# The convolution's three VectorE taps in the other direction, with the halo addition between the first and the second

## The chip, the cores and the metric

The kernel runs on one core of a Trainium2 chip. The metric is the device time of one execution in microseconds. A profile of one execution gives the start and the duration of every instruction on TensorE (PE), VectorE (DVE), ScalarE (ACT), GpSimd (POOL) and the DMA queue of SyncE (SP).

## The reference

One transformer block on 4 sequences of 1024 tokens with 256 features: a Mamba-2 layer, then a layer of 32 small experts. The change lies in the Mamba layer's causal convolution, which runs along the tokens of each sequence, channel by channel, with four taps:

```
xbc = zxbcdt[..., D_INNER:D_INNER + CONV_DIM]
y = zeros_like(x)
for k in range(4):                      # K - 1 = 3 tokens of zeros stand ahead of each sequence
    y = y + xp[:, k:k + S, :] * w[:, k]
xbc = silu(y + b)
```

So y at token t is w3·x[t] + w2·x[t-1] + w1·x[t-2] + w0·x[t-3] + b. The convolved x goes on into a chunked state-space scan (chunks of 128 tokens), a skip term D·x, a gate silu(z), a normalisation and the output projection.

## The kernel before

**Pieces, groups, tiles.** The 4096 tokens are worked through in 8 pieces of 512 (`SUP`, number `sc`): each sequence is an even piece, its first half, and an odd piece, its second half. Within a piece the 4096 channels of x go in 8 groups of 512 (`g`; over all pieces the groups are numbered `k` from 0 to 63), and a group is 4 tiles of 128 channels (`i` from 0 to 3), channels on partitions and 512 tokens along the row. A group's scan has 4 chunks (`c`), numbered `n = 4k + c` over the whole program.

**One tile's way.** PE computes the tile's x into the single PSUM bank `bp` (`x_tile`, L450 to L452: three passes of high and low halves). ACT reads it once for tap 3 and the bias, x_t = w3·bp + b (`tap`, L895), and signals `a_tap`. DVE then adds the other three taps in place, each a multiply-and-add from `bp` into `x_t` over the tokens from the shift on (`conv`, L1293), and each signals `d_cv`. PE may overwrite `bp` with the next tile only when the third has signalled. So x_tile(k, 1), (k, 2), (k, 3) and the first tile of z wait for the taps of the tile ahead.

**The halo.** In an odd piece the first three tokens also need the last three of the even piece ahead. The even piece saves them (`edge`, L894), POOL weighs them once per group (`edges`, signals `p_edge`), and DVE adds the result to the first three columns of `x_t` (L1288, 128 x 3 elements, `d_edge`).

**Around it.** Every engine's instructions run in the order in which they are written out. DVE's loop over k interleaves `conv` of a later group with the scan of the present one: `turned` (L1224, dt·x), `mixed` (L1234), `scaled_out` (L1245, decays the carried state's output in place in PSUM, signals `d_ys`), `state_sum` (L1262), `y_of` (L1273, the skip term, signals `d_v`), and, at some chunks, `slot`: the steps that prepare the next piece. PE's `chunk_out(n)` (L571) waits for `scaled_out(n)`. POOL's loop runs `gated` (L1667, z·y, after `y_of`), `scale_state` (L1641, after PE's L552), `decayed` (L1654), `add_square` (L1683), and the low halves of the weights, `low_z` (L1609, `wz_lo`) and `low_x` (L1603). The last odd piece has no next piece to prepare.

After the 8 pieces comes the expert layer, which the change does not touch.

Of the kernel before, what the change touches and what calls it, by code (L numbers as in the profile page):

```python
# [6 lines left out]
ALU = mybir.AluOpType  # L7
# [16 lines left out]
HALO = TAPS - 1  # L24
QB = SEQ // P
GT = 4
GH = GT * P // HD
NGRP = XT // GT
# [28 lines left out]
def adaln_mamba_moe(nc, x, w_in, conv_w, conv_b, a_row, d_col, dt_bias, norm_w, w_out, gate_t, wgu, wd, c_t, wmod,  # L57
                    ident, ident_bf, tril, neg_mask, head_sel, pair_sel, expert_sel, keep, out):
    ctx = ExitStack()
    with ctx:  # L60
        def sb(name, shape, dt=F32):
            return ctx.enter_context(nc.sbuf_tensor(name, shape, dt))
# [84 lines left out]
        edge_w = sb("edge_w", [P, XT, HALO])  # L147
# [917 lines left out]
        def _(v):  # L1065
# [211 lines left out]
            def conv(k, i, tap):  # L1277

                if not 0 <= k < NIT:
                    return  # L1280
                sc, g = divmod(k, NGRP)
                at = x_t[:, k % 2, i, :]
                if tap == 0:
                    v.wait_ge(a_tap, GT * k + i + 1)
                    if sc % 2 == 1:
                        if i == 0:
                            v.wait_ge(p_edge, k - NGRP * (sc + 1) // 2 + 1)
                        v.tensor_tensor(at[:, 0:HALO], at[:, 0:HALO], edge_w[:, GT * g + i, :], ALU.add).then_inc(d_edge, 1)  # L1288
                        v.wait_ge(d_edge, (k - NGRP * (sc + 1) // 2) * GT + i + 1)
                else:  # L1290
                    v.wait_ge(d_cv, HALO * (GT * k + i) + tap)
                shift = tap + 1
                v.scalar_tensor_tensor(out=at[:, shift:SUP], in0=bp[:, 0:SUP - shift], scalar=cw[:, GT * g + i, HALO - shift:HALO - shift + 1],  # L1293
                                       in1=at[:, shift:SUP], op0=ALU.mult, op1=ALU.add).then_inc(d_cv, 1)

            def slot(n):

                if n == -CH:
                    gate_rows(0)
                    gate_rows(1)  # L1300
                elif n in (1 - CH, 2 - CH):
                    gate_rows(n + CH + 1)
                if not 0 <= n < UNITS:
                    return
                sc, u = divmod(n, CH * NGRP)
                now = {0: ("st0", "st1"), 1: ("st2", "st3"), 2: ("ag0", "ve"), 5: ("xh0", "xh1"), 6: ("xh2", "xh3"),
# [3 lines left out]
                if u == 5 and sc > 0:  # L1310
                    mean_square(sc - 1)
                if u in now and sc + 1 < NSUP:
                    pro_at(sc + 1, *now[u])
                if u in (8, 9, 11, 14) and sc > 0:
                    normed(sc - 1, (8, 9, 11, 14).index(u))
# [11 lines left out]
            for k in range(-3, NIT + 1):  # L1327
                n = CH * k
                turned(n + 3)
                conv(k + 1, 2, 2)  # L1330
                y_of(n + 2)
                mixed(n + 3, 1)
                slot(n + 2)
                conv(k + 1, 3, 0)
                conv(k + 1, 3, 1)
                scaled_out(n + 3)
                slot(n + 3)
# [575 lines left out]
```

## Time and profile before

| | us |
|---|---|
| median of 3 runs | 3444.44 (3437.45 to 3446.56) |
| the profiled execution, its own time | 3445.87 |
| its span, first to last instruction | 3444.0 |
| DVE busy with the halo addition, 128 times | 67.7 |
| DVE busy with the three taps, 768 times | 573.2 |

The span is what the profile shows; the profiled execution took 1.87 us more around it. PE is busy for 3176.3 us of the span, DVE for 2456.6, ACT for 1787.2 and POOL for 1846.5. Busy times include an instruction's time in which it stands on its engine without getting on.

### The profile page before, as it was taken

Reading aid. Unit: us, or ns where it says so; the run is one execution under the profiler, and the core shown is the slowest. Engines: PE = TensorE matmul, PEld = TensorE weight load, DVE = VectorE, ACT = ScalarE, POOL = GpSimd, SP = SyncE. Lnnn points to the kernel's source line nnn. Section 1 sums busy time; section 2 is a strip of 40 time slices with the busy share of each in tenths; the row PEclk is TensorE's granted clock in tenths of the full one; section 3 lists DMA queues with packets and bytes.
Section 4 is the critical chain, followed back from the end, with each engine's and each line's share of the span. In section 5 each row is a group of like instructions: output and inputs, shape, how many; then the busy total and the mean of one; then the engine's idle time right before and its main releaser. Section 6 shows DMA issues by size and latency. Waiting matters only on the chain.

```text
span 3444.0 us, 61332 instructions
## 1 busy us (share of the span) xinstructions
PE 3176.3 (92%) x21120; PEld 2616.9 (76%) x21120; DVE 2456.6 (71%) x5217; ACT 1787.2 (52%) x3068; POOL 1846.5 (54%) x1788
## 2 busy tenths in 40 slices
PE   5989998999999899999989989999589999999999
PEld 3666776776777677677767767777489999999999
DVE  5767787888778878778877877787466555555554
ACT  2555665666665566665556656656333333333332
POOL 1666665566665566666556766666653333233233
PEclk7999999999999999999999999999799999999999
DMA  2222222322222222222223223222300000000000
GB/s 80 83 70 84 86 67 69 92 75 76 71 86 80 69 76 82 69 75 83 78 72 89 66 57 86 82 82 69 142 8 7 14 8 14 8 14 7 8 14 7
DMA packets 204374, 206.99 MB, mean 60 GB/s; under 512 B 21760, under 2 KB 160704, under 8 KB 203296
## 3 DMA queue, kind: packets, MB, share of 16 engines
q1 hardware_dynamic: 204064, 202.95, 20.2%
q8 instruction: 184, 3.01, 0.4%
q14 instruction: 126, 1.03, 0.1%
HBM read 187.69 MB, written 15.20 MB: 59 GB/s over the span
## 4 chain that ended last, share of the span: by engine, by line
PE 66%; DVE 21%; issue 6%; ACT 3%; POOL 3%; SPq 0%; DMA 0%; DVEq 0%; ACTq 0%; POOLq 0%
PE bank L608 7%; PE bank L450 7%; PE bank L770 6%; PE bank L771 6%; PE bank L772 6%; PE bank L452 6%; PE bank L451 6%; PE bank L571 5%; DVE x_t L1293 5%; PE bank L591 4%; PE bank L552 3%; PE bank L522 3%; PE bank L536 2%; DVE x_t L1288 1%; DVE x_t L1273 1%
## 5 line engine op out<-in xcount | busy, mean ns | idle before, releaser
L1667 POOL TENSOR_TENSOR z_t<-z_t,x_t 128x512 f32<-128x512 f32 x256 | 331.8, 1296 | 610.0 <-DVE x_t L1273 610.0
L1778 POOL TENSOR_TENSOR hid_lo<-hid,hid_hi 128x256 fp32r<-128x256 f32 x384 | 284.1, 740 | 638.9 <-ACT hid_hi L1031 638.8
L1293 DVE SCALAR_TENSOR_TENSOR x_t<-bank,cw,x_t 128x511 f32<-128x511 f32 (+2 forms) x768 | 573.2, 746 | 59.2 <-ACT x_t L895 43.8
L608 PE MATMUL bank<-wout,z_t 128*128 128x256 f32 x2048 | 492.0, 384 | 2.8 <-POOL z_t L1667 2.8
L608 PEld LDWEIGHTS bank<-wout,z_t 128*128 128x128 f32 x2048 | 389.2, 193 | 93.2 <-issue 33.8
L1041 ACT ACTIVATE hid<-bank 128x256 f32<-128x256 f32 x384 | 147.1, 383 | 596.4 <-PE bank L772 596.2
L770 PE MATMUL bank<-h_hi,wgu_hi 128*128 128x256 f32 x1536 | 442.9, 288 | 9.8 <-issue 9.8
L771 PE MATMUL bank<-h_lo,wgu_hi 128*128 128x256 f32 x1536 | 436.9, 284 | 0.0
L772 PE MATMUL bank<-h_hi,wgu_lo 128*128 128x256 f32 x1536 | 435.4, 283 | 0.0
L911 ACT ACTIVATE bank<-bank 128x512 f32<-128x512 f32 x512 | 280.1, 580 | 278.0 <-PE bank L536 276.5
L1511 DVE TENSOR_TENSOR hid<-hid,bank 128x256 f32<-128x256 f32 x384 | 161.6, 421 | 357.0 <-PE bank L772 307.1
L1224 DVE TENSOR_TENSOR dtx<-bank,dt 128x512 f32<-128x512 f32 x256 | 176.1, 688 | 299.6 <-PE bank L522 278.9
L1234 DVE TENSOR_TENSOR mix<-bank,gram 128x512 f32<-128x512 f32 x512 | 351.2, 686 | 45.0 <-ACT bank L911 43.1
L571 PEld LDWEIGHTS bank<-mix,dtx 128*64 128x64 f32 x4096 | 222.3, 137 | 176.2 <-issue 176.2
L571 PE MATMUL bank<-mix,dtx 128*64 128x128 f32 x4096 | 283.5, 281 | 58.9 <-DVE bank L1245 58.5
L1683 POOL TENSOR_TENSOR sq_acc<-sq_acc,sq_tile 128x512 f32<-128x512 f32 x248 | 317.9, 1282 | 0.7
L1273 DVE SCALAR_TENSOR_TENSOR x_t<-x_t,dcol,bank 128x128 f32<-128x128 f32 x1024 | 286.4, 343 | 32.4 <-PE bank L571 30.0
L770 PEld LDWEIGHTS bank<-h_hi,wgu_hi 128*128 128x128 f32 x1536 | 296.8, 193 | 10.7 <-issue 10.7
L1641 POOL TENSOR_TENSOR state<-state,decays 128x512 f32<-128x512 f32 x192 | 202.7, 1056 | 186.4 <-PE bank L552 186.3
L771 PEld LDWEIGHTS bank<-h_lo,wgu_hi 128*128 128x128 f32 x1536 | 297.2, 193 | 0.0
L772 PEld LDWEIGHTS bank<-h_hi,wgu_lo 128*128 128x128 f32 x1536 | 296.9, 193 | 0.1
L895 ACT ACTIVATE x_t<-bank,cb,cw 128x512 f32<-128x512 f32 x256 | 198.3, 775 | 158.8 <-PE bank L452 158.8
(212 smaller groups left out, 7749.0 us busy)
## 6 DMA issues: line engine op xcount, KB each, us to landing
grow<-exp_cs SPq DMA_DIRECT2D x448, 128.0 KB, 3.6
wx_raw<-in_w_in SPq DMA_DIRECT2D x64, 512.0 KB, 4.3
wz_raw<-in_w_in SPq DMA_DIRECT2D x64, 512.0 KB, 4.1
wout<-w_out_norm SPq DMA_DIRECT2D x56, 512.0 KB, 3.4
wgu_raw<-in_wgu SPq DMA_DIRECT2D x4, 1536.0 KB, 14.7
x_ln<-in_x SPq DMA_DIRECT2D x8, 512.0 KB, 4.7
wout<-in_w_out SPq DMA_DIRECT2D x8, 512.0 KB, 3.7
rows_m<-cs_parts SPq DMA_DIRECT2D x256, 6.0 KB
```

What stands on the lines that cost most here:

```text
L571: mm = pe.matmul(bi[HD * a:HD * (a + 1), i * P:(i + 1) * P], dtx[:, n % 2, h * HD:(h + 1) * HD], mix[:, n % 2, h // 4, (h % 4) * P:(h % 4 ...
L608: mm = pe.matmul(bacc[c // 2][:, (c % 2) * DM:(c % 2 + 1) * DM], z_t[:, k % 2, i, c * P:(c + 1) * P], wout[:, k % 2, i, :], start=(g == 0 ...
L770: pe.matmul(out, w_h, x_h, start=start, stop=False, **kw)
L771: pe.matmul(out, w_h, x_l, start=False, stop=False, **kw)
L772: return pe.matmul(out, w_l, x_h, start=False, stop=stop, **kw)
L911: act.activation(bu[q][:, :], bu[q][:, :], ACT.Exp).then_inc(a_ex, 1)
L1234: v.tensor_tensor(four(mix[:, n % 2, q, :]), four(bu[q][:, :]), gram[:, sc % 2, c * P:(c + 1) * P].unsqueeze(1).to_broadcast([P, 4, P]), A ...
L1273: ins = v.scalar_tensor_tensor(out=at, in0=at, scalar=dcol[:, m:m + 1], in1=bi[:, i * P:(i + 1) * P], op0=ALU.mult, op1=ALU.add)
L1293: v.scalar_tensor_tensor(out=at[:, shift:SUP], in0=bp[:, 0:SUP - shift], scalar=cw[:, GT * g + i, HALO - shift:HALO - shift + 1], in1=at[: ...
L1667: pool.tensor_tensor(z_t[:, k % 2, :, at], z_t[:, k % 2, :, at], x_t[:, k % 2, :, at], ALU.mult).then_inc(p_gate, 1)
L1683: pool.tensor_tensor(acc, acc, sq_tile[:, j % 2, :], ALU.add).then_inc(p_sq, 1)
L1778: pool.tensor_tensor(hid_lo[:, m % HIDS, :], hid[:, m % 3, :], hid_hi[:, m % HIDS, :].bitcast(F32), ALU.subtract).then_inc(ff_lo, 1)
```

## The change

The taps are done in the order of shift 3, 2, 1 instead of 1, 2, 3. In an odd piece the halo addition stood ahead of the first tap, which waited for it, and now stands behind the first tap, which writes tokens 3 to 511 only. The second tap (from token 2 on) now waits for the halo addition as well as for the first tap.

```
                 if tap == 0:
                     v.wait_ge(a_tap, GT * k + i + 1)
-                    if sc % 2 == 1:
-                        if i == 0:
-                            v.wait_ge(p_edge, k - NGRP * (sc + 1) // 2 + 1)
-                        v.tensor_tensor(at[:, 0:HALO], at[:, 0:HALO], edge_w[:, GT * g + i, :], ALU.add).then_inc(d_edge, 1)
-                        v.wait_ge(d_edge, (k - NGRP * (sc + 1) // 2) * GT + i + 1)
                 else:
                     v.wait_ge(d_cv, HALO * (GT * k + i) + tap)
-                shift = tap + 1
+                    if tap == 1 and sc % 2 == 1:
+                        v.wait_ge(d_edge, (k - NGRP * (sc + 1) // 2) * GT + i + 1)
+                shift = HALO - tap
                 v.scalar_tensor_tensor(out=at[:, shift:SUP], in0=bp[:, 0:SUP - shift], ...).then_inc(d_cv, 1)
+                if tap == 0 and sc % 2 == 1:
+                    if i == 0:
+                        v.wait_ge(p_edge, k - NGRP * (sc + 1) // 2 + 1)
+                    v.tensor_tensor(at[:, 0:HALO], at[:, 0:HALO], edge_w[:, GT * g + i, :], ALU.add).then_inc(d_edge, 1)
```

On DVE, in the last odd piece, tile 0 of a group, with the semaphores that each row waits for, before:

```order
L1262 TENSOR_TENSOR state<-state,bank 128x512 [waits p_sm,s_mm]
L1288 TENSOR_TENSOR x_t<-x_t,edge_w 128x3 [waits p_edge,a_tap]
L1293 SCALAR_TENSOR_TENSOR x_t<-bank,cw,x_t 128x511 [waits d_edge]
L1293 SCALAR_TENSOR_TENSOR x_t<-bank,cw,x_t 128x510 [waits d_cv]
L1293 SCALAR_TENSOR_TENSOR x_t<-bank,cw,x_t 128x509 [waits d_cv]
```

and in the changed kernel:

```order
L1262 TENSOR_TENSOR state<-state,bank 128x512 [waits p_sm,s_mm]
L1290 SCALAR_TENSOR_TENSOR x_t<-bank,cw,x_t 128x509 [waits a_tap]
L1295 TENSOR_TENSOR x_t<-x_t,edge_w 128x3 [waits p_edge]
L1290 SCALAR_TENSOR_TENSOR x_t<-bank,cw,x_t 128x510 [waits d_edge,d_cv]
L1290 SCALAR_TENSOR_TENSOR x_t<-bank,cw,x_t 128x511 [waits d_cv]
```

The halo addition moved behind one tap, and the wait for it from the first tap to the second.

On DVE, tiles 2 and 3 of the same group, where `scaled_out` (L1245) of two different chunks stands between the taps, before:

```order
L1288 TENSOR_TENSOR x_t<-x_t,edge_w 128x3 [waits a_tap]
L1293 SCALAR_TENSOR_TENSOR x_t<-bank,cw,x_t 128x511 [waits d_edge]
L1245 TENSOR_TENSOR bank<-grow,bank 128x512 [waits ld_grow0,i_mm]
L1293 SCALAR_TENSOR_TENSOR x_t<-bank,cw,x_t 128x510 [waits d_cv]
...
L1288 TENSOR_TENSOR x_t<-x_t,edge_w 128x3 [waits a_tap]
L1293 SCALAR_TENSOR_TENSOR x_t<-bank,cw,x_t 128x511 [waits d_edge]
L1293 SCALAR_TENSOR_TENSOR x_t<-bank,cw,x_t 128x510 [waits d_cv]
L1245 TENSOR_TENSOR bank<-grow,bank 128x512 [waits ld_grow1,i_mm]
```

and in the changed kernel:

```order
L1290 SCALAR_TENSOR_TENSOR x_t<-bank,cw,x_t 128x509 [waits a_tap]
L1295 TENSOR_TENSOR x_t<-x_t,edge_w 128x3
L1245 TENSOR_TENSOR bank<-grow,bank 128x512 [waits ld_grow0,i_mm]
L1290 SCALAR_TENSOR_TENSOR x_t<-bank,cw,x_t 128x510 [waits d_edge,d_cv]
...
L1290 SCALAR_TENSOR_TENSOR x_t<-bank,cw,x_t 128x509 [waits a_tap]
L1295 TENSOR_TENSOR x_t<-x_t,edge_w 128x3
L1290 SCALAR_TENSOR_TENSOR x_t<-bank,cw,x_t 128x510 [waits d_edge,d_cv]
L1245 TENSOR_TENSOR bank<-grow,bank 128x512 [waits ld_grow1,i_mm]
```

In tile 2 the halo addition now stands directly ahead of `scaled_out`; in tile 3 both taps and the halo addition are still ahead of it. The instructions and their number are the same on every engine, and the order on PE, ACT, POOL and SP is the same.

## Rows read from the trace of the kernel before

**Rows 1.** The chain that ended last, share of the span by engine.

```profile
PE 66%; DVE 21%; issue 6%; ACT 3%; POOL 3%; SPq 0%; DMA 0%; DVEq 0%; ACTq 0%; POOLq 0%
```

**Rows 2.** Windows, two groups each, even then odd: length, busy us by engine.

```profile
2070.00:2136.60 66.60, 66.60 (x419) 51.69 (x418) 51.65 (x99) 44.70 (x71) 45.11 (x44) 1.00 0.30 85
2312.10:2381.70 69.60, 65.92 (x413) 50.98 (x412) 53.83 (x103) 42.60 (x60) 44.00 (x34) 1.00 0.30 81
```

**Rows 3.** Groups by shape on DVE: busy us, mean ns | idle before.

```profile
L1293 DVE SCALAR_TENSOR_TENSOR x_t<-bank,cw,x_t 128x511 f32<-128x511 f32 x256 | 191.4, 748 | 49.5 <-ACT x_t L895 43.8
L1288 DVE TENSOR_TENSOR x_t<-x_t,edge_w 128x3 f32<-128x3 f32 x128 | 67.7, 529 | 40.8 <-ACT x_t L895 40.4
```

**Rows 4.** The same view, DVE, from 2136.6 to 2416 us (last odd piece).

```profile
L1288 DVE TENSOR_TENSOR x_t<-x_t,edge_w 128x3 f32<-128x3 f32 x32 | 18.2, 567 | 18.3 <-ACT x_t L895 18.3
```

**Rows 5.** Window of the third odd piece, line L1288 alone: length, DVE busy.

```profile
1549.60:1850.50 300.90, 16.48 (x32) 0.98 0.28 79
```

**Rows 6.** Waits of PE in the last odd piece: us in total, times, longest.

```profile
PE bank L571 <- DVE bank L1245: 10.1, 8, 1.6
PE bank L450 <- DVE x_t L1293: 4.5, 9, 1.1
```

**Rows 7.** Waits of PE in the third odd piece.

```profile
PE bank L571 <- DVE bank L1245: 12.8, 8, 3.6
```

**Rows 8.** Timeline of DVE, group 61 (last odd piece): start, duration, [idle before].

```profile
2313.49 0.46 DVE L1288 TENSOR_TENSOR x_t<-x_t,edge_w 128x3 f32<-128x3 f32 x1
2313.99 2.32 DVE L1293 SCALAR_TENSOR_TENSOR x_t<-bank,cw,x_t 128x511 f32<-128x511 f32 x3
...
2318.87 0.41 DVE L1288 TENSOR_TENSOR x_t<-x_t,edge_w 128x3 f32<-128x3 f32 x1 [0.77 <-ACT x_t L895]
...
2324.66 0.16 DVE L1288 TENSOR_TENSOR x_t<-x_t,edge_w 128x3 f32<-128x3 f32 x1 [0.93 <-ACT x_t L895]
2324.86 0.75 DVE L1293 SCALAR_TENSOR_TENSOR x_t<-bank,cw,x_t 128x511 f32<-128x511 f32 x1
2325.52 0.68 DVE L1245 TENSOR_TENSOR bank<-grow,bank 128x512 f32<-128x512 f32 x1
...
2327.97 0.74 DVE L1293 SCALAR_TENSOR_TENSOR x_t<-bank,cw,x_t 128x509 f32<-128x509 f32 x1
...
2331.27 1.25 DVE L1288 TENSOR_TENSOR x_t<-x_t,edge_w 128x3 f32<-128x3 f32 x1 [0.75 <-ACT x_t L895]
```

**Rows 9.** Timeline of POOL, the same group.

```profile
2312.66 1.27 POOL L1667 TENSOR_TENSOR z_t<-z_t,x_t 128x512 f32<-128x512 f32 x1
...
2317.99 1.27 POOL L1683 TENSOR_TENSOR sq_acc<-sq_acc,sq_tile 128x512 f32<-128x512 f32 x1
...
2324.78 1.04 POOL L1641 TENSOR_TENSOR state<-state,decays 128x512 f32<-128x512 f32 x1 [0.29 <-PE bank L552]
2325.78 2.37 POOL L1609 TENSOR_TENSOR wz_lo<-wz_raw,wz_hi 128x1024 fp32r<-128x1024 f32 x1
...
2331.24 1.27 POOL L1683 TENSOR_TENSOR sq_acc<-sq_acc,sq_tile 128x512 f32<-128x512 f32 x1
```

**Rows 10.** Timeline of PE, the same group.

```profile
2316.36 0.50 PE L450 MATMUL bank<-h_hi,wx_hi 128*128 128x512 f32 x1 [0.46 <-DVE x_t L1293]
...
2328.76 0.50 PE L450 MATMUL bank<-h_hi,wx_hi 128*128 128x512 f32 x1
...
2334.84 1.09 PE L571 MATMUL bank<-mix,dtx 128*64 128x128 f32 x16 [1.37 <-DVE bank L1245]
```

**Rows 11.** Timeline of DVE, tile 2 of group 45 (third odd piece).

```profile
1753.49 0.30 DVE L1288 TENSOR_TENSOR x_t<-x_t,edge_w 128x3 f32<-128x3 f32 x1
```

**Rows 12.** Timeline of POOL at the same place.

```profile
1753.73 2.37 POOL L1609 TENSOR_TENSOR wz_lo<-wz_raw,wz_hi 128x1024 fp32r<-128x1024 f32 x1
```

**Rows 13.** Timeline of DVE, tile 2 of group 42 (third odd piece).

```profile
1633.33 0.86 DVE L1288 TENSOR_TENSOR x_t<-x_t,edge_w 128x3 f32<-128x3 f32 x1
```

**Rows 14.** Timeline of POOL at the same place.

```profile
1634.13 2.37 POOL L1609 TENSOR_TENSOR wz_lo<-wz_raw,wz_hi 128x1024 fp32r<-128x1024 f32 x1
```

## The prediction

> **What bounds the kernel now.** I read the chain that ended last first: 66% of it is PE and 21% DVE [rows 1], so PE sets the time and DVE sets it where PE waits for it. Then two windows of the same loop, two groups each and with nothing of a next piece to prepare: in the even piece PE is busy all 66.60 us, in the last odd piece 65.92 of 69.60 [rows 2]. An odd group is thus (69.60 - 66.60) / 2 = 1.5 us longer, and nearly all of it is PE waiting. The waits of PE say for whom: in the last odd piece 10.1 us in 8 waits of `chunk_out` (L571) for `scaled_out` (L1245), and 4.5 us in 9 waits of x or z tiles (L450) for the third tap [rows 6]. If all 32 odd groups became like even ones, that would be 32 x 1.5 = 48 us; no effect on the halo can give more.
>
> What makes the odd group late is seen at the halo addition. It writes three columns and takes 0.16 us where nothing hinders it [rows 8], but 0.529 us on average [rows 3]. Lay DVE's and POOL's timelines on each other. Tile 0's addition ends at 2313.49 + 0.46 = 2313.95, POOL's L1667 at 2312.66 + 1.27 = 2313.93. Tile 1's ends at 2319.28, POOL's L1683 at 2319.26. Tile 3's ends at 2332.52, the next L1683 at 2332.51 [rows 8, 9]. So the addition, which reads two SBUF tiles, stands until the POOL instruction that is running when it begins has ended. The taps, with one operand in PSUM, keep their 0.748 us [rows 3].
>
> **What the change removes, adds and moves.** No instruction comes or goes, and no DMA moves. The taps keep their cost: the three lengths stay the same, in the other order. Even pieces (half of all groups) change in nothing but this, which I cost at nothing. The 128 additions move behind one tap and so ask for their operands about 0.66 us after the tap begins: an instruction without a wait starts 2325.52 - 2324.86 = 0.66 after a tap does, a dependent tap (2.32 - 0.75) / 2 = 0.785 after [rows 8]. The added wait of the second tap is behind both instructions that it names, so it costs the 0.04 us that the first tap waits behind an addition now (2313.95 to 2313.99). What counts is whether POOL is busy 0.66 us later. I go through group 61.
>
> Tile 0: the first tap would start at 2313.49, the addition at 2314.15. L1667 is over since 2313.93, and POOL then stands idle until PE gives it work. The addition takes 0.16, and the second tap starts at 2314.35 instead of 2313.99 + 0.785 = 2314.78. Gain 0.42, of 0.46 that PE waits for this tile [rows 10].
>
> Tile 1: asks at 2319.53, L1683 ended at 2319.26. By the same steps the second tap is 0.37 earlier. No idle time of PE shows ahead of the next x tile, though its start follows the third tap closely; the gain lies between 0 and 0.37. I take 0.2, halfway.
>
> Tile 2: now free at 0.16 us. It would ask at 2324.66 + 0.66 = 2325.32, when L1641 has run since 2324.78 and runs to 2325.82 [rows 9]. `scaled_out` and the second tap behind it start at about 2325.79 instead of 2325.52. That is a loss of 0.27, and it passes on: PE's next x tile starts at 2328.76, 0.05 after the third tap's end at 2328.71 [rows 8, 10]. Loss 0.27 (0.2 to 0.36, as the instruction behind starts ahead of the addition's end or after it).
>
> Tile 3: asks at 2331.93 and still stands until L1683 ends, to 2332.52. But the first tap has run under this wait, so the second starts at 2332.56 instead of 2332.56 + 0.785. `scaled_out` follows 0.785 earlier, and PE waits 1.37 for it [rows 10]. Gain 0.785.
>
> Sum for such a group: 0.42 + 0.2 - 0.27 + 0.785 = 1.13 us. The last odd piece has 8 groups: 9.1 us, of 14.6 that PE waits there [rows 6].
>
> In the other three odd pieces DVE also prepares the next piece. Their additions take 16.48 us per piece against 18.2 [rows 5, 4], so a like group is worth 1.13 x 16.48 / 18.2 = 1.0. But in three of their eight groups DVE reaches tile 2 late: in group 45 the addition starts at 1753.49, and POOL's L1609 begins at 1753.73 and lasts 2.37 [rows 11, 12]. Today the addition passes ahead of it. Afterwards it asks at 1754.15 and stands until 1756.10 + 0.02; `scaled_out` starts near 1756.06 instead of 1753.49 + 0.30 + 0.04 + 0.66 = 1754.49. That is a loss of 1.57, and here DVE is what PE waits for (12.8 us in the piece at L571 alone) [rows 7]. Tile 3 gives 0.785 of it back in the best case, tiles 0 and 1 about 0.1. So such a group loses between 0.7 and 1.6; I take 1.1, the middle. Each of these pieces: 5 x 1.0 - 3 x 1.1 = 1.7 gained, three of them 5.1.
>
> Altogether 9.1 + 5.1 = 14.2 us, 0.4%. Against the profiled execution's own 3445.87 that is 3431.7; that execution lies 1.4 above the median of the runs, so the forecast is 3430.
>
> **The rivals.**
>
> *POOL's L1609 holds the addition in every group (slower).* In ordinary groups L1641 is followed at once by L1609, 2325.78 to 2328.15 [rows 9]. My sum lets the addition in at the seam. Against this rival speaks group 42: the addition began before the seam at 1633.33 and ended at 1634.19, although L1609 is put down from 1634.13 on [rows 13, 14]. For it speaks only that this addition had waited since before. If it is shut out, each of the 23 other odd groups loses 2.37 more, 54 us: 3430 + 54 = 3484. From six such groups on (14.2 / 2.37) the change is slower. The Trainium skill's page "SBUF — State Buffer", section "Who interferes with whom", says of two-SBUF-input VectorE instructions and GpSimd ones that whoever issues first has the shared ports for its whole instruction and the other blocks fully; the trace agrees on the blocking (0.02 us after POOL's end, three times above). By that page alone an addition that loses the seam would stand for all of L1609.
>
> *The late groups cost all they can (no change).* If in the nine groups nothing is given back, and the tile 3 addition there is hindered too, each loses about 2 instead of 1.1: 14.2 - 9 x 0.9 = 6 gained, 3439. For it: DVE is packed there. Against: group 45's own tile 3 stands behind POOL too, which the tap can cover.
>
> *The order is worth nothing (no change).* The same instructions run with one wait each, so DVE's busy time would only move: 3444. Against: PE's waits hang on single places and not on DVE's sum. The Trainium skill's page "VectorE: DVE Perf Modes", section "The DRAIN you can't avoid", says that a semaphore between VectorE instructions costs nothing extra and that only their number counts. By that rule the removed wait gives nothing; where nothing hinders, the wait is indeed only 0.04 [rows 8].
>
> *The late groups pass the seam (faster still).* If the gains of tiles 0 and 1 bring DVE to tile 2 earlier against POOL, the request of 1754.15 would have to fall before 1753.77, when L1609 takes over: 0.38 earlier, about what one tile gains. Then these nine gain 1 instead of losing 1.1: 14.2 + 9 x 2.1 = 33, so 3411. Against: PE and POOL's L1641 move earlier with DVE wherever PE waits for DVE.
>
> **How the numbers follow.** A measurement of this kernel can tell about 0.3%, 10 us, from no change. My forecast (gain of 8 to 22) has a chance of 0.55; the seam rival 0.07; the costly late groups 0.21; nothing 0.05; the passed seam 0.12. Of the forecast's 0.55 I put 0.47 beyond 10 us. Faster: 0.47 + 0.12 = 0.59. Same: 0.08 + 0.21 + 0.05 = 0.34. Slower: 0.07. The forecast's own range is 3422 to 3436. The range for 8 in 10 takes in most of the costly late groups and most of the passed seam: 3413 to 3441.
>
> **What would show it.** In the profile after: in the last odd piece PE's wait at L571 falls from 10.1 to about 4 and at L450 from 4.5 to about 3, with the wait ahead of tile 1 nearly gone; its groups take 33.7 us each instead of 34.8. The additions of tiles 0 and 1 take 0.16, tile 2's about 0.5, tile 3's about 0.6. In the third odd piece three additions of tile 2 take about 2 us and end with L1609. Even groups stay at 33.3. The prediction is wrong if tile 2's addition ends with L1609 in ordinary groups, if tile 0's meets POOL again, or if the 1.37 at L571 stays while its cause is gone, which would mean that PE waited there for something else too.

## The result, and the profile after

| | before, us | changed, us |
|---|---|---|
| median, 9 runs each | 3444.44 (3437.45 to 3448.82) | 3434.66 (3428.22 to 3439.46) |
| the profiled execution, its own time | 3445.87 | 3433.84 |
| its span | 3444.0 | 3431.9 |

The ratio is 0.9974, with an interval from 0.9964 to 0.9984. The kernel is 9 us (5.5 to 12.4) faster: surely faster, but by a little less than the 0.3% that the prediction calls faster. 3434.66 lies 4.7 us above the forecast and inside its range.

DVE's lines after the change are L1290 for the taps and L1295 for the addition; on POOL `low_z` is L1610, `scale_state` L1642, `gated` L1668, `add_square` L1684. The groups by shape on DVE (busy us, mean ns | idle time before them) answer to [rows 3].

```profile
L1290 DVE SCALAR_TENSOR_TENSOR x_t<-bank,cw,x_t 128x509 f32<-128x509 f32 x256 | 190.3, 743 | 87.5 <-ACT x_t L895 85.7
...
L1295 DVE TENSOR_TENSOR x_t<-x_t,edge_w 128x3 f32<-128x3 f32 x128 | 59.0, 461 | 0.0
```

The taps cost what they did. The addition fell only from 529 to 461 ns: it still stands behind POOL, in other places. Two windows of two groups each, even then odd, answer to [rows 2]: the even one still has 66.60 us, the odd one 67.48 for 69.60.

```profile
2064.00:2130.60 66.60, 65.86 (x413) 51.61 (x418) 51.72 (x98) 44.73 (x71) 45.09 (x45) 1.00 0.30 86
2305.90:2373.38 67.48, 65.08 (x407) 50.96 (x413) 51.12 (x102) 42.60 (x61) 44.07 (x34) 1.00 0.29 81
```

PE's busy time is to be read with care here: the even window, as long as before, shows six matmuls fewer and 0.74 less busy time, so these are records that the trace lacks. The odd window lacks six too; with 0.74 for them PE is idle for 67.48 - 65.08 - 0.74 = 1.7 us instead of 3.7.

The waits of PE in the last odd piece (us in total, times, longest) answer to [rows 6]:

```profile
PE bank L571 <- DVE bank L1245: 3.5, 7, 0.6
...
PE bank L450 <- DVE x_t L1290: 2.4, 9, 0.4
```

Group 61 on DVE shows the four additions, as [rows 8] did: start, duration, [idle before].

```profile
2306.52 0.74 DVE L1290 SCALAR_TENSOR_TENSOR x_t<-bank,cw,x_t 128x509 f32<-128x509 f32 x1
2307.17 0.15 DVE L1295 TENSOR_TENSOR x_t<-x_t,edge_w 128x3 f32<-128x3 f32 x1
2307.43 1.53 DVE L1290 SCALAR_TENSOR_TENSOR x_t<-bank,cw,x_t 128x510 f32<-128x510 f32 x2
...
2312.21 0.15 DVE L1295 TENSOR_TENSOR x_t<-x_t,edge_w 128x3 f32<-128x3 f32 x1
...
2317.89 0.52 DVE L1295 TENSOR_TENSOR x_t<-x_t,edge_w 128x3 f32<-128x3 f32 x1
2318.34 0.68 DVE L1245 TENSOR_TENSOR bank<-grow,bank 128x512 f32<-128x512 f32 x1
...
2324.75 0.41 DVE L1295 TENSOR_TENSOR x_t<-x_t,edge_w 128x3 f32<-128x3 f32 x1
2325.26 0.75 DVE L1290 SCALAR_TENSOR_TENSOR x_t<-bank,cw,x_t 128x510 f32<-128x510 f32 x1
```

POOL beside it, as in [rows 9]:

```profile
2317.35 1.04 POOL L1642 TENSOR_TENSOR state<-state,decays 128x512 f32<-128x512 f32 x1 [0.29 <-PE bank L552]
2318.35 2.37 POOL L1610 TENSOR_TENSOR wz_lo<-wz_raw,wz_hi 128x1024 fp32r<-128x1024 f32 x1
...
2323.87 1.27 POOL L1684 TENSOR_TENSOR sq_acc<-sq_acc,sq_tile 128x512 f32<-128x512 f32 x1
```

Tiles 0 and 1 are free (0.15). Tile 2's addition ends at 2317.89 + 0.52 = 2318.41, just after L1642 (2318.39) and ahead of L1610, although L1610 is put down from 2318.35: it passes the seam, the place between two POOL instructions that follow at once on each other. Tile 3's ends with L1684, at 2325.16 against 2325.14. PE waits for what is left (as in [rows 10]):

```profile
2321.58 0.50 PE L450 MATMUL bank<-h_hi,wx_hi 128*128 128x512 f32 x1 [0.26 <-DVE x_t L1290]
...
2326.76 1.09 PE L571 MATMUL bank<-mix,dtx 128*64 128x128 f32 x16 [0.47 <-DVE bank L1245]
```

In the other three odd pieces the waits at L571 went the other way. Of the third one (1549 to 1850 us), as [rows 7], where it was 12.8 in 8:

```profile
PE bank L571 <- DVE bank L1245: 13.3, 10, 2.9
```

Group 43, the first of three late groups in that piece, on DVE at tile 2:

```profile
1665.72 0.73 DVE L1290 SCALAR_TENSOR_TENSOR x_t<-bank,cw,x_t 128x509 f32<-128x509 f32 x1
1666.37 2.21 DVE L1295 TENSOR_TENSOR x_t<-x_t,edge_w 128x3 f32<-128x3 f32 x1
1668.50 0.68 DVE L1245 TENSOR_TENSOR bank<-grow,bank 128x512 f32<-128x512 f32 x1
```

On POOL at the same place:

```profile
1665.20 1.04 POOL L1642 TENSOR_TENSOR state<-state,decays 128x512 f32<-128x512 f32 x1 [0.29 <-PE bank L552]
1666.20 2.36 POOL L1610 TENSOR_TENSOR wz_lo<-wz_raw,wz_hi 128x1024 fp32r<-128x1024 f32 x1
```

And PE, which had not waited for tile 2's `scaled_out` before:

```profile
1669.33 1.09 PE L571 MATMUL bank<-mix,dtx 128*64 128x128 f32 x16 [1.19 <-DVE bank L1245]
...
1678.36 1.09 PE L571 MATMUL bank<-mix,dtx 128*64 128x128 f32 x16 [1.38 <-DVE bank L1245]
```

The addition begins 0.17 us after L1610 has begun, so it stands for all of it, with `scaled_out` behind it. Exactly 9 of tile 2's 32 additions are like this, three in each odd piece in which DVE prepares the next one. The other 23 all end within 0.03 us of the end of L1642. The groups of the nine are called late below, all others ordinary.

**Where the time went.** I measured each group's length from ACT's first copy (L895) of one group to that of the next, in both traces:

| groups | before to after | sum, us |
|---|---|---|
| last odd piece, 7 whole groups | 245.1 to 237.6, mean -1.07 (34.82 to 33.71 in group 61) | -7.5, for 8 groups -8.6 |
| 15 ordinary groups of the other odd pieces | mean -0.94 | -14.2 |
| 9 late groups | 36.7 to 38.4; 46.5 to 47.4; 40.3 to 42.2; mean +1.52 | +13.7 |
| 24 groups of even pieces after the first | | +0.4 |
| first piece | 309.4 to 307.7 | -1.7 |
| outside of these | the rest | -1.8 |

Together -12.1, the difference of the two spans; the odd pieces have -9.1 of it. The three preparing pieces gave 0.5 us together.

### The profile page after: what moved, and what is told of

Same layout as the page of the kernel before. It is cut to its first block, busy times and chain, and to the rows that moved or that the text cites. A ratio compares the mean times of both kernels' runs of the same rounds, so it can differ in the third digit from the quotient of the medians.

```text
span 3431.9 us, 61236 instructions
## 1 busy us (share of the span) xinstructions
PE 3149.9 (92%) x20928; PEld 2618.2 (76%) x21120; DVE 2437.5 (71%) x5217; ACT 1787.7 (52%) x3068; POOL 1846.8 (54%) x1788
## 4 chain that ended last, share of the span: by engine, by line
PE 62%; DVE 23%; issue 7%; ACT 4%; POOL 3%; SPq 0%; DMA 0%; DVEq 0%; ACTq 0%; POOLq 0%
PE bank L450 7%; PE bank L608 6%; PE bank L770 6%; DVE x_t L1290 6%; PE bank L771 6%; PE bank L772 6%; PE bank L452 6%; PE bank L451 6%; PE bank L571 5%; PE bank L591 4%; PE bank L552 3%; PE bank L522 2%; PE bank L536 2%; DVE state L1262 2%; DVE x_t L1273 2%
## 5 line engine op out<-in xcount | busy, mean ns | idle before, releaser
L1668 POOL TENSOR_TENSOR z_t<-z_t,x_t 128x512 f32<-128x512 f32 x256 | 331.7, 1296 | 596.9 <-DVE x_t L1273 596.9
L1290 DVE SCALAR_TENSOR_TENSOR x_t<-bank,cw,x_t 128x509 f32<-128x509 f32 (+2 forms) x768 | 571.8, 745 | 104.2 <-ACT x_t L895 85.7
L1234 DVE TENSOR_TENSOR mix<-bank,gram 128x512 f32<-128x512 f32 x512 | 350.5, 685 | 48.3 <-ACT bank L911 46.5
L571 PEld LDWEIGHTS bank<-mix,dtx 128*64 128x64 f32 x4096 | 221.8, 137 | 173.7 <-issue 173.7
L571 PE MATMUL bank<-mix,dtx 128*64 128x128 f32 x4096 | 282.5, 280 | 56.2 <-DVE bank L1245 55.8
L1684 POOL TENSOR_TENSOR sq_acc<-sq_acc,sq_tile 128x512 f32<-128x512 f32 x248 | 317.9, 1282 | 1.3 <-ACT sq_tile L905 0.7
L1642 POOL TENSOR_TENSOR state<-state,decays 128x512 f32<-128x512 f32 x192 | 203.2, 1059 | 184.0 <-PE bank L552 183.9
L895 ACT ACTIVATE x_t<-bank,cb,cw 128x512 f32<-128x512 f32 x256 | 198.3, 775 | 162.1 <-PE bank L452 162.1
```

The source lines that it names most:

```text
L571: mm = pe.matmul(bi[HD * a:HD * (a + 1), i * P:(i + 1) * P], dtx[:, n % 2, h * HD:(h + 1) * HD], mix[:, n % 2, h // 4, (h % 4) * P:(h % 4 ...
L1234: v.tensor_tensor(four(mix[:, n % 2, q, :]), four(bu[q][:, :]), gram[:, sc % 2, c * P:(c + 1) * P].unsqueeze(1).to_broadcast([P, 4, P]), A ...
L1668: pool.tensor_tensor(z_t[:, k % 2, :, at], z_t[:, k % 2, :, at], x_t[:, k % 2, :, at], ALU.mult).then_inc(p_gate, 1)
L1684: pool.tensor_tensor(acc, acc, sq_tile[:, j % 2, :], ALU.add).then_inc(p_sq, 1)
```

## Experiments

Each ratio is to the kernel before as it ran beside the experiment: a median of 3447.21 in 9 runs for wait alone, tile 2 ahead, halves and the operand in PSUM, 3444.07 in 23 runs for the other three.

The theory: the first tap now runs under the time in which the addition stands behind POOL (tiles 0, 1 and 3), and nine late groups give most of it back, because tile 2's addition now stands for all of L1610. The rival: it is the wait or the direction of the taps that matters, not the place.

**Direction alone.** The taps in the new order, the addition and the wait as before.

```diff
+                    if sc % 2 == 1:
+                        ... the addition, d_edge, ahead of the first tap as before
+                        v.wait_ge(d_edge, (k - NGRP * (sc + 1) // 2) * GT + i + 1)
-                    if tap == 1 and sc % 2 == 1:
-                        v.wait_ge(d_edge, (k - NGRP * (sc + 1) // 2) * GT + i + 1)
```

> The kernel before with one edit: the taps run in the order of shift 3, 2, 1. The halo addition stays ahead of the first tap and the first tap still waits for it. If the gain of the kernel with the addition ahead and no wait (23 us) comes from the dropped wait and from what it sets off, this one is as the kernel before: within 3 us of it, groups of the last odd piece 34.8 us, the additions of tiles 0 to 3 there 0.46, 0.41, 0.16 and 1.25 us. Rival: the direction itself is worth something (the first tap starts on later columns, the third ends on the earliest), then the 23 us or a good part of them show here.

3444.24 in 12 runs against 3444.07 in 23: ratio 0.9999 (0.9989 to 1.0009). The addition is where it was:

```profile
L1288 DVE TENSOR_TENSOR x_t<-x_t,edge_w 128x3 f32<-128x3 f32 x128 | 67.6, 528 | 40.9 <-ACT x_t L895 40.6
```

The direction by itself is worth nothing. It only makes the rest possible, since the first tap no longer touches the halo's columns.

**Wait alone.** The new order, the addition ahead of the first tap as before, but the first tap does not wait for it; the second does.

```diff
                     v.wait_ge(a_tap, GT * k + i + 1)
+                    if sc % 2 == 1:
+                        ... the addition, d_edge, ahead of the first tap
-                if tap == 0 and sc % 2 == 1:
-                    ... the addition behind the first tap
```

> The taps run in the order of shift 3, 2, 1, but the halo addition stays ahead of the first tap, and the first tap no longer waits for it. Theory (the addition stands until the POOL instruction that is running has ended, and the change gains by letting the first tap run under that time): nothing gets ahead of the standing addition, so its mean stays near 0.53 us, an odd group of the last piece stays at 34.8 us less at most 0.1 per tile for the wait, and the whole is 0 to 5 us faster than before, 3439 to 3444. Rival (the change gains because the first tap no longer waits for the addition, or because of the direction of the taps): all of the measured 10 us come here too, 3434.

3423.87 (3418.58 to 3428.93), ratio 0.9936 (0.9923 to 0.995): 10.8 us below the changed kernel's median, 13 by the two ratios. Both expectations missed. DVE in its group 61, tiles 2 and 3, shows two reasons.

```profile
2303.11 0.16 DVE L1288 TENSOR_TENSOR x_t<-x_t,edge_w 128x3 f32<-128x3 f32 x1 [0.95 <-ACT x_t L895]
2303.18 0.74 DVE L1294 SCALAR_TENSOR_TENSOR x_t<-bank,cw,x_t 128x509 f32<-128x509 f32 x1
...
2309.63 0.16 DVE L1288 TENSOR_TENSOR x_t<-x_t,edge_w 128x3 f32<-128x3 f32 x1 [0.66 <-ACT x_t L895]
2309.71 1.53 DVE L1294 SCALAR_TENSOR_TENSOR x_t<-bank,cw,x_t 128x509 f32<-128x509 f32 x2
```

On POOL beside tile 3:

```profile
2308.45 1.28 POOL L1668 TENSOR_TENSOR z_t<-z_t,x_t 128x512 f32<-128x512 f32 x1 [1.85 <-DVE x_t L1273]
2309.68 1.27 POOL L1684 TENSOR_TENSOR sq_acc<-sq_acc,sq_tile 128x512 f32<-128x512 f32 x1
```

First, the tap without a wait begins 0.08 us after a free addition begins, so the two overlap; a waiting one begins 0.20 us after (2324.66 to 2324.86 in [rows 8]). That is 0.12 us a tile. I had priced the wait at 0.04, the gap behind the addition's end. The Trainium skill's page "VectorE: DVE Perf Modes", section "The DRAIN you can't avoid", measured a chain of copies in which semaphores cost nothing extra; these traces differ from that by 0.12 us where the instruction ahead is a 0.16 us one. Second, and larger: tile 3's addition now begins 0.05 ahead of L1684 instead of 0.03 behind L1683's start [rows 8, 9], is let in at the seam behind L1668, and takes 0.16 instead of 1.25. Seven of the eight groups of the last odd piece do so and take 33.4 to 34.6 us; the eighth, group 60, misses the seam (1.22) and takes 34.74. So 0.1 us of DVE time decides about 1.1 to 1.3 us of the group. Not all of the 13.3 us between the profiled span and that of the changed kernel is due to this: the late groups are 13.0 us shorter together, the ordinary ones of their pieces 6.0 longer, those of the last piece 0.4 shorter. Another 7.6 us lie in even pieces, which have no addition (the end of the next section comes back to them), and outside of the groups 1.7 go the other way.

**The wait kept at tile 2.** The same kernel, but in tile 2 the first tap waits for the addition, which puts 0.12 us back into DVE's way to tile 3.

```diff
+                        if i == 2:
+                            v.wait_ge(d_edge, (k - NGRP * (sc + 1) // 2) * GT + i + 1)
```

> The addition ahead and no wait for it, as in the kernel that gained 23 us, but at tile 2 the first tap does wait for the addition. Theory (dropping the wait at tile 2 brings tile 3's addition 0.08 us earlier against POOL, just ahead of L1683 instead of 0.03 us behind its start, so that it is let in at the seam and takes 0.16 instead of 1.25 us): with the wait back at tile 2 alone, tile 3's addition in the last odd piece stands 1.2 us again, a group there takes 34.5 us or more instead of 33.4, and the whole loses 8 to 14 us of the 23, 3431 to 3437. Rival (each dropped wait gives its own 0.12 us and no more happens): a quarter of the gain goes, 3429 at most, and tile 3's addition keeps its 0.16 us.

3439.79 (3428.71 to 3447.77, 12 runs), ratio 0.9986 (0.9973 to 0.9999). Tile 3 of group 61 is back to 1.25, and so is every tile 3 of the last odd piece (1.02 to 1.25); the groups take 34.57.

```profile
2318.14 1.25 DVE L1288 TENSOR_TENSOR x_t<-x_t,edge_w 128x3 f32<-128x3 f32 x1 [0.75 <-ACT x_t L895]
```

POOL's `add_square`, which has line 1686 here, begins 0.04 earlier:

```profile
2318.10 1.27 POOL L1686 TENSOR_TENSOR sq_acc<-sq_acc,sq_tile 128x512 f32<-128x512 f32 x1
```

So the seam is decided by that 0.12, and the waits at tiles 0, 1 and 3 together give 34.82 - 34.57 = 0.25 us a group. The median is above the 3431 to 3437 that the theory expected, and its runs spread over 19 us. The spread goes with TensorE's granted clock: the six executions with a mean of 0.971 or 0.972 took 3441.9 to 3447.8, the six with 0.973 to 0.975 took 3428.7 to 3437.7. The profiled one (3432.0, at 0.973) is of the second kind.

**Tile 2 ahead.** The changed kernel, but in tile 2 the addition stands ahead of the first tap, which doesn't wait for it.

```diff
                     v.wait_ge(a_tap, GT * k + i + 1)
+                    if sc % 2 == 1 and i == 2:
+                        ... the addition, d_edge
-                if tap == 0 and sc % 2 == 1:
+                if tap == 0 and sc % 2 == 1 and i != 2:
```

> The changed kernel, but tile 2's halo addition stays ahead of its first tap; tiles 0, 1 and 3 have it behind. Theory (tile 2 is the only tile that loses, 0.27 us in an ordinary odd group and 1.57 in the three groups per piece in which it meets wz_lo): a group of the last odd piece takes 33.45 instead of 33.71 us, the three late groups of the other odd pieces fall from 38.4, 47.4 and 42.2 us to about 36.5, 46.3 and 39.8, the group with a late tile 2 (33rd, third of its piece) loses 0.75 again, and the whole is about 28 us faster than before, 3416 (3408 to 3424). Rival (the late groups are longer for another reason, such as DVE's preparation steps meeting POOL elsewhere): only the 0.27 per ordinary group comes back, 3430 to 3433.

3424.62 (3420.23 to 3425.31), ratio 0.9936 (0.9923 to 0.995). It is 10 us below the change, 13 by the two ratios, where the theory had expected some 18. In group 43 the addition begins ahead of the seam and gets in between `scale_state` and `low_z`:

```profile
1659.74 0.57 DVE L1286 TENSOR_TENSOR x_t<-x_t,edge_w 128x3 f32<-128x3 f32 x1
1660.23 0.73 DVE L1292 SCALAR_TENSOR_TENSOR x_t<-bank,cw,x_t 128x509 f32<-128x509 f32 x1
```

POOL's `scale_state` and `low_z` (lines 1644 and 1612 here):

```profile
1659.25 1.04 POOL L1644 TENSOR_TENSOR state<-state,decays 128x512 f32<-128x512 f32 x1 [0.32 <-PE bank L552]
1660.25 2.37 POOL L1612 TENSOR_TENSOR wz_lo<-wz_raw,wz_hi 128x1024 fp32r<-128x1024 f32 x1
```

The late groups go back from 38.4, 47.3 and 42.3 to 36.7, 45.6 and 41.2 in the third odd piece (39.6 for the last of them in the second), and all nine get 15.0 us back, so the place of tile 2's addition is what they lost by. In the third group of each preparing piece the addition now stands for 0.85 instead of 0.19, and the group loses 0.65, as expected (0.75). But the ordinary groups of the last piece only go from 33.71 to 33.63, not by the 0.27 that tile 2 had been charged with: PE's waits for the x tiles nearly vanish, and those at L571 grow from 3.5 to 5.3.

```profile
PE bank L571 <- DVE bank L1245: 5.3, 7, 0.9
...
PE bank L450 <- DVE x_t L1292: 0.4, 1, 0.4
```

**`low_z` in halves.** The changed kernel, with L1610 done in two instructions of half its size.

```diff
-                pool.tensor_tensor(wz_lo[:, :, :], wz_raw[:, :, :], wz_hi[:, :, :].bitcast(F32), ALU.subtract).then_inc(p_lz, 1)
+                for h in range(KD):
+                    ins = pool.tensor_tensor(wz_lo[:, h, :], wz_raw[:, h, :], wz_hi[:, h, :].bitcast(F32), ALU.subtract)
+                ins.then_inc(p_lz, 1)
```

> The changed kernel, but POOL's wz_lo (2.37 us) is done in two instructions of half the size. Theory (tile 2's addition in the late groups stands until the POOL instruction in progress ends, and can get in at the seam between two): in those nine groups it takes about 0.8 to 1.0 us instead of 1.9 to 2.2, each late group gains about 1.1 us, and the whole is about 8 to 12 us faster than the changed kernel, 3423 to 3427. Rival (it waits for all of wz_lo's work, or for something else): no gain against the changed kernel, 3434, or a little slower for one more POOL instruction per group.

3428.89 (3426.72 to 3437.05), ratio 0.9957 (0.9943 to 0.9971). That is 5.8 us below the change where 8 to 12 were expected, and the two intervals overlap, so the whole shows little; the additions show more. Tile 2's in the late groups of the third odd piece fall from 2.21, 1.94 and 1.94 to 1.13, 0.85 and 0.85, each ending 0.02 after the first half: they are let in at the new seam. The mean of all additions is 387 ns for 461.

```profile
L1295 DVE TENSOR_TENSOR x_t<-x_t,edge_w 128x3 f32<-128x3 f32 x128 | 49.6, 387 | 0.0
```

Group 43 gets back 38.4 - 37.3 = 1.1, the whole of what its addition got shorter. Groups 44 and 45 stay at 47.3 and 42.1; their like in the other two preparing pieces get back 0.2 to 2.1, and all nine 7.7 us together. So the price of a stand in these six is not shown by this run.

**One operand in PSUM.** The changed kernel, with another instruction as the halo addition: it computes w3·bp + edge_w from PSUM, at the same place, and POOL adds the bias to `edge_w` once per group.

```diff
-                    v.tensor_tensor(at[:, 0:HALO], at[:, 0:HALO], edge_w[:, GT * g + i, :], ALU.add).then_inc(d_edge, 1)
+                    v.scalar_tensor_tensor(out=at[:, 0:HALO], in0=bp[:, 0:HALO], scalar=cw[:, GT * g + i, HALO:HALO + 1],
+                                           in1=edge_w[:, GT * g + i, :], op0=ALU.mult, op1=ALU.add).then_inc(d_edge, 1)
...
+                pool.tensor_tensor(edge_w[:, at, :], edge_w[:, at, :], cb[:, at].unsqueeze(2).to_broadcast([P, GT, HALO]),
+                                   ALU.add).then_inc(p_edge, 1)
```

> The changed kernel, but the halo instruction computes the three columns anew from the PSUM bank, w3 times it plus a table that now holds the bias too (one more small POOL addition per group in the even pieces), so that only one of its tensors lies in SBUF; its place in the order is that of the changed kernel. Theory (what stands is an instruction with both tensors in SBUF): all 128 take 0.15 to 0.2 us whatever POOL does, the waits of PE for L1245 in the last odd piece fall from 3.5 us to under 1, the late groups lose nothing, odd groups come to 33.3 us, and the whole is 35 to 50 us faster than before, 3394 to 3410. Rival (a small VectorE instruction between two others stands for a reason of its order, not of POOL): the durations stay at a mean of 0.46 us and the time near 3434.

3410.25 (3408.78 to 3411.4), ratio 0.9898 (0.9883 to 0.9913). All 128 now take about 0.21:

```profile
L1295 DVE SCALAR_TENSOR_TENSOR x_t<-bank,cw,edge_w 128x3 f32<-128x3 f32 x128 | 26.9, 210 | 0.0
```

In group 43 tile 2's begins at the same place in `low_z` (0.17 after its start) and is not held; `scaled_out` starts 0.13 after it instead of 2.13.

```profile
1655.14 0.21 DVE L1295 SCALAR_TENSOR_TENSOR x_t<-bank,cw,edge_w 128x3 f32<-128x3 f32 x1
1655.27 0.68 DVE L1245 TENSOR_TENSOR bank<-grow,bank 128x512 f32<-128x512 f32 x1
```

POOL (`low_z` has line 1611 here):

```profile
1654.97 2.37 POOL L1611 TENSOR_TENSOR wz_lo<-wz_raw,wz_hi 128x1024 fp32r<-128x1024 f32 x1
```

So what is held is an instruction with both operands in SBUF. The opcode changed as well, but it is not the cause. `scaled_out`, a TENSOR_TENSOR like the old addition but with one operand in PSUM, takes its 0.68 us under the same L1611. And a SCALAR_TENSOR_TENSOR with both tensors in SBUF is held: L1131 takes 0.75 us, but 1.67 the seven times that it begins while L1669 (`gated` here) still has 1.12 us to run. The Trainium skill's page "SBUF — State Buffer", section "Who interferes with whom", says that a VectorE instruction with at most one SBUF input does not contend with GpSimd outside of the two-port modes; the trace agrees, 0.21 us under 2.37 of POOL. The time is 0.25 us above the range that was expected (3394 to 3410), and PE still waits 2.2 us for L1245 in the last odd piece, not under 1.

**The same, ahead of the first tap, without a wait.**

```diff
                     v.wait_ge(a_tap, GT * k + i + 1)
+                    if sc % 2 == 1:
+                        ... the scalar_tensor_tensor of the last kernel, d_edge
-                if tap == 0 and sc % 2 == 1:
-                    ... the same behind the first tap
```

> The halo instruction that reads PSUM and takes 0.21 us whatever POOL does, but ahead of the first tap and without a wait of the first tap for it; the second tap waits for both. Theory: without POOL the place hardly counts; ahead it costs 0.08 us to the start of the first tap, behind it costs the second tap 0.13 to 0.2 us, so this is 0 to 4 us faster than the same instruction behind the first tap (ratio to the kernel before 0.9885 to 0.990 against 0.9898 there). Rival (putting the addition behind the first tap is a gain by itself): it is 5 us or more slower than that kernel.

3408.28 (3403.73 to 3411.43), ratio 0.9892 (0.9876 to 0.9908), with groups of 33.13 for 33.26 us in the last odd piece. The two intervals overlap: with POOL out of the way the place no longer makes a difference that can be measured. These two are the fastest kernels found, 24 and 26 us below the change, 26 and 28 by the ratios.

## Why the prediction came out as it did

**Right: the mechanism and the ordinary group.** The sum was 1.13 us for a group of the last odd piece, and group 61 fell by 34.82 - 33.71 = 1.11. The signs are there: L571's wait 10.1 to 3.5 (4 expected), L450's 4.5 to 2.4 (3 expected), tiles 0 and 1 at 0.15, tile 2 at 0.52 and past the seam. Over the seven whole groups it is 1.07, and 0.94 in the ordinary groups of the other odd pieces (1.0 expected). Tile 3's addition takes 0.41, not 0.6, as it begins 0.88 us after L1684 (2323.87 to 2324.75) and not 0.66 + 0.03 = 0.69.

**Right: the seam.** The rival in which L1610 shuts the addition out in every group is excluded: 23 additions of tile 2 pass, nine stand for L1610, and these nine are the ones foreseen.

**Wrong: the size of the late group's loss.** The prediction set 1.1, the middle of 0.7 to 1.6; nine groups lost 1.52 on average, from 0.8 (group 44) to 2.04 (group 45), and six of them lost more than 1.6. With 1.52 the sum would have been 9.1 + 15 - 13.7 = 10.4, close to the 9.1 that the odd pieces show. The step that failed is "tile 3 gives 0.785 of it back in the best case, tiles 0 and 1 about 0.1". In group 43 nothing came back: tile 2's late `scaled_out` made a new wait of 1.19 at its own L571, and then tile 3's L571, where PE waited 0.71, waits 1.38. Tile 3's addition there (1675.52) now comes 0.05 us after the start of POOL's L1584, work for the next piece, and stands for 1.24 us where it had stood for 0.52. In group 45 the new wait is 1.30, and the old one of 3.6 [rows 7] still is 2.9; some of its 2.04 may be due to the granted clock (0.92 after, 0.96 before), but its like in the other two pieces lost 1.82 and 1.85 at the same clock as before. Tile 2 ahead again gives 1.1 to 1.7 us per late group of the third odd piece back, 1.67 on average over all nine, so the cause is shown; how much of a group's loss falls on which later wait is only read from the trace.

**Mis-sized, and made up for by luck: the waits and tile 2.** The wait of the first tap, 0.04 in the rival on the order, costs 0.12 us, as a waiting tap does not overlap the addition; the sum did not use it. The added wait of the second tap, which the sum does use, was put at 0.04 as well. Behind a free addition the second tap starts 0.11 us after its end (2307.32 to 2307.43, 2312.36 to 2312.47), at tile 3 0.10 (2325.16 to 2325.26). That takes up to 0.07 from the gain at each of tiles 0, 1 and 3, some 0.2 together. And tile 2's 0.27 was charged in full, but undoing it gave 0.08 back per group of the last odd piece, since PE then waits at L571: 0.19 too much. The two errors are of one size and opposite sign. So the 1.13 was met by luck in its terms; that the two cancel is worked out from these rows, and no run shows it alone.

**The rivals.** "The order is worth nothing" is right for the direction (0.9999) and wrong for the wait and for the place. "The late groups cost all they can" had named the right place and a loss of 2 each, 3439; the measured 1.52 lies between it and the forecast, as does the time. What I had no rival for: that dropping the wait alone, with the addition left where it was, beats the change (3423.87). It keeps tile 2 ahead of `low_z` and moves tile 3 ahead of a seam. At one mean granted clock, 0.974, its two executions took 3423.9 and 3424.1, the change's four 3428.2 to 3434.7.

**What is left of the 12.1.** 3 us lie in stretches without any halo work (the first piece and what surrounds the groups). What differs there is TensorE's granted clock. Its price is seen in group 37, which is in an even piece. Its window in the kernel before, with the wait alone and with tile 2 ahead, as [rows 2], the granted clock being the third number from the end (1 is 2.4 GHz, and time at 1.2 GHz counts half):

```profile
1442.46:1483.02 40.56, 35.11 (x202) 26.56 (x201) 32.52 (x60) 21.46 (x36) 25.47 (x26) 0.92 0.18 51
1430.70:1469.92 39.22, 33.41 (x199) 25.60 (x201) 32.52 (x60) 21.46 (x36) 25.24 (x26) 0.96 0.18 50
1432.96:1475.01 42.05, 36.23 (x199) 27.63 (x201) 32.52 (x60) 21.47 (x36) 25.29 (x25) 0.88 0.17 48
```

DVE and ACT are as busy in all three. Each 0.04 of the clock, some 3.3 us at the lower level, goes with 1.3 to 1.5 us. In the first piece TensorE was at the lower level for 52.3 us before and 44.4 after, and from the start of the last group to the end for 63.4 and 56.4. By group 37 these 15 us are worth about 6 (an estimate), enough for the 3. Why the clock fell for less time is not shown. It differs between executions of one kernel too: of 23 of the kernel before, the four with a mean of 0.970 took 3449.4 to 3450.1, the three with 0.975 took 3437.5 to 3441.1. So these 3 us are no part of what was predicted. The odd pieces gave 9.1 of the 14.2; from 3444.44 that alone would be 3435.3, inside the forecast's range but near its slow end.

## What to carry to other kernels

A tiny VectorE instruction with two SBUF operands stood here for what was left of the GpSimd instruction that it met, up to 2.2 us for work of 0.16: look at which one it meets in every group, not at the mean. Moving it under independent work gained where that work covered the stand, and lost where the move brought it into a longer GpSimd instruction; if one operand can be read from PSUM instead, the question goes away, here with four times the gain (1.02% against 0.26%). A term that stands on an offset of 0.05 us against another engine is to be priced with both outcomes. And before a few us are put down to an edit, compare the granted clock in stretches that the edit doesn't touch.

## What the runs showed of the hardware

- An addition that waits when a POOL instruction ends is let in ahead of the next, though that one is put down as begun 0.04 earlier. One that comes after the next has begun stands for all of it: 0.03 us after at tile 3 (1.25 us against 0.16), 0.17 us after at tile 2 (2.21 against 0.57).
- A tap that waits for nothing begins 0.08 us after the start of a free 0.16 us addition, one that waits for it 0.20 us after.
- The addition with one operand in PSUM takes 0.21 us whatever POOL runs, against 0.15 to 0.16 for the free one with both in SBUF: 0.05 dearer alone, 0.25 cheaper on average.
- The same instructions of group 37 took 39.22, 40.56 and 42.05 us at a mean granted TensorE clock of 0.96, 0.92 and 0.88.
